# A LayerNorm tail in a recurrence-and-feed-forward layer: two groups of projection matmuls moved ahead of its column sums, two others under its row arithmetic

## The chip, the cores and the metric

One Trainium2 chip, the same program on 8 NeuronCores, each with its own 2048 tokens. The metric is the device time in microseconds of the slowest core. Before the change it was 1258.69 us (median of two runs, 1258.07 and 1259.30).

## The reference, cut to what matters

```python
x = L0_attn_x                                    # (2, 8192, 1024) f32
# layer 0: a diagonal recurrence over the tokens, then a quantised feed-forward
h = x @ W_in.T + b_in
s = s * decay + B_p * h_t ;  y_t = C_p * s       # scan over the sequence
out = LN(y @ W_out.T + b_out) * gamma + beta
x = layernorm(x + out)
Wq = clip(round(W / scale)) * scale              # per tensor, 8 bits, and LoRA terms
g = gelu(x @ Wq_fc.T + ...)                      # 1024 -> 4096
x = layernorm(x + g @ Wq_proj.T + ...)           # 4096 -> 1024
```

## The kernel before, in words

A core holds its activations with the features on the 128 partitions (8 chunks of 128) and 512 tokens along the free axis, a sub-block. First it quantises the two big weights and writes them to memory as bf16 (`prep_weight`). Then `emit_mega` runs twice (`ROUNDS`), each time over two sub-blocks, 0 and 1, of 512 tokens.

In a round, stages A, B, y and C make the recurrence half for both sub-blocks: the input matmul, the scan on VectorE, and the output matmul. `stage_D_head` (line 643) is the LayerNorm of that output, and `stage_D_tail` (line 660) that of the residual sum; the result is `sz`. `szb_cast` turns `sz` into the bf16 operand `sscr`.

The feed-forward of a sub-block has four quarters of its 4096 hidden features. `fc_quarter(q)` (line 680) makes eight groups, jj 0 to 7; a group is 8 accumulating matmuls of 128x512 into one bank of PSUM and one Gelu on ScalarE that empties it into `sG`. The banks go round in the order pA, pB, pW0, pW1 (`FCRING`), so jj 0 is in pA, jj 1 in pB, jj 2 and 3 in pW, jj 4 in pA again. `pj_half` (line 697) is the projection over two quarters: eight output chunks of 16 matmuls, emptied by ScalarE (first half, into `gaf`) or VectorE (second half).

`ln_stats` (line 473) is in every LayerNorm. VectorE or ScalarE makes the squares `gsq` and the bf16 copy `gob`. TensorE then makes the column sums, 16 matmuls with one output row each, into `pst0` (the profile writes pst). The row arithmetic follows on one row of 512: Square on ScalarE, a subtraction on VectorE, Ln and Exp on ScalarE, a product on VectorE. TensorE broadcasts the two rows to 128 partitions with matmuls into `pbc`, which ScalarE copies to `sab` and `smub`. Between the product and the first broadcast stands a hook: a piece of other TensorE work that the caller gives.

```python
            if mid_hook is not None:
                mid_hook()
            P.emit("t", "matmul", pbc[:], so1f[0:1, :], A_,
                   start=True, stop=True, reads=["so1f", "srow"], writes=["pbc"])
            P.emit("s", "copy", sab[:], pbc[:], reads=["pbc"], writes=["sab"])
```

The order of each engine's work is the order in which the Python code emits it; nothing reorders it. `Prog.emit` (lines 131 and 132 of the profile's rows lie in it) adds the semaphore waits from who wrote and read each key. The queues of DMA issues are those of SP (`"q"`) and POOL (`"g"`), in the same order of emission.

Around the change, the order is: `stage_D_head(1)` with projection chunks 0 and 1 of sub-block 0 in its hook, the other chunks of that first `pj_half`, then `stage_D_tail(1, 1)` with groups 0 and 1 of quarter 2 (weights in `gwin`, operand `sscr`, both of sub-block 0) in its hook. Then `prebias(0)` (line 739), eight ScalarE instructions that add a bias to `sz` of sub-block 0; the load of `gx1`, which lies where `sxt1` was, through SP; the rest of quarter 2; loads of `gx0` and `gwout`; and quarter 3, whose weights are in `s1`. In the profile's names gx stands for `gx0` and `gx1`, gb for `gb0` and `gb1`, s for `s1`, pW for the four banks `pW0` to `pW3`.

Of the kernel before, what the change touches and what calls it, by code (L numbers as in the profile page):

```python
# [164 lines left out]
def build_nc():  # L165
# [26 lines left out]
    with es:  # L192
# [331 lines left out]
        swin = sb("swin", [128, NCH, D], BF16)  # L524
# [15 lines left out]
        gwin = gat("gwin", [128, NCH, 1024], BF16, offset=addr(swin))  # L540
# [119 lines left out]
        def stage_D_tail(p, it, mid_hook=None):  # L660
            zsl = slice(it * TT, (it + 1) * TT)
            zkeys = [f"sz{it}_{c}" for c in range(NCH)]
            ln_stats(sxt2[p][:], [f"sxt{p}"], gsq, sstk[0:4], gob[:],
                     sstk[4:8], sq_eng="v", mid_hook=mid_hook)
            for h in range(2):
                cs = slice(4 * h, 4 * h + 4)
                hb = lambda ap2d: ap2d.rearrange(
                    "p (a n) -> p a n", a=1).broadcast_to([128, 4, TT])
                P.emit("v", "tensor_tensor", sz[:, cs, zsl], sxt2[p][:, cs, :],
                       hb(sab[:]), ALU.mult,  # L670
                       reads=[f"sxt{p}", "sab"], writes=zkeys[4 * h:4 * h + 4])
                P.emit("v", "tensor_tensor", sz[:, cs, zsl], sz[:, cs, zsl],
                       hb(smub[:]), ALU.subtract,
                       reads=zkeys[4 * h:4 * h + 4] + ["smub"],
                       writes=zkeys[4 * h:4 * h + 4])
# [4 lines left out]
        def fc_quarter(q, pieces, jjs=None):  # L680
            for jj in (range(8) if jjs is None else jjs):
                m = 8 * q + jj
                pX, pk = FCRING[m % 4]
                for k in range(NCH):
                    sl, ky, klo = next((s, y, lo) for (s, y, lo, hi) in pieces
                                       if lo <= k < hi)
                    P.emit("t", "matmul", pX[:],
                           sl[:, k - klo, jj * 128:(jj + 1) * 128],
                           sscr[:, k, :],
                           start=(k == 0), stop=(k == NCH - 1),  # L690
                           accum=(k > 0),
                           reads=[ky, f"sscr{k // 4}"], writes=[pk])
                P.emit("s", "activation", sG[:, m % 16, :], pX[:], AF.Gelu,
                       bias=sbfc[:, m:m + 1], scale=sscal[:, 1:2],
                       reads=[pk, "sbfc", "sscal"], writes=["sG"])

        def pj_half(sub, slotL, keyL, slotH, keyH, first, js=None,
                    emit_evac=True):
            zsl = slice(sub * TT, (sub + 1) * TT)
            for j in (range(NCH) if js is None else js):  # L700
                pX, pk = PJRING[j % 4]
                korder = (list(range(8, 16)) + list(range(8))) if first \
                    else list(range(16))
                for idx, k in enumerate(korder):
                    sl, ky = (slotL, keyL) if k < 8 else (slotH, keyH)
                    P.emit("t", "matmul", pX[:],
                           sl[:, k % 8, j * 128:(j + 1) * 128], sG[:, k, :],
                           start=(idx == 0), stop=(idx == 15),
                           accum=(idx > 0), reads=[ky, "sG"], writes=[pk])
                if emit_evac:  # L710
                    pj_evac(sub, j, first)
# [27 lines left out]
        def prebias(sub):  # L739
            zsl = slice(sub * TT, (sub + 1) * TT)  # L740
            for c in range(NCH):
                P.emit("s", "activation", sz[:, c, zsl], sz[:, c, zsl],
                       AF.Identity, bias=col(C_BPJ, c),
                       reads=[f"sz{sub}_{c}", "sv", "sscr0", "sscr1"],
                       writes=[f"sz{sub}_{c}"])
# [22 lines left out]
        def wload(eng, sem, dst, src, wkeys, hkeys):  # L768
            P.emit(eng, "dma_start", out=dst[:], in_=src,
                   reads=wkeys + hkeys, writes=hkeys, sem=sem)  # L770

        def emit_mega(r):
# [39 lines left out]
            if r == 0:  # L812
# [28 lines left out]
            pj_evac(0, 1, True)  # L841
            pj_half(0, gx0, "sxt0", gwout, "swout", first=True,
                    js=range(2, NCH))
            stage_D_tail(1, 1, mid_hook=lambda: fc_quarter(
                2, [(gwin, "swin", 0, 8)], jjs=[0, 1]))
            prebias(0)
            wload("q", "wd", gx1, wpj_d[:, 24:32, :], pjk[24:32],
                  ["sxt1"])
            fc_quarter(2, [(gwin, "swin", 0, 8)], jjs=range(2, 8))
            wload("q", "wd", gx0, wpj_d[:, 0:8, :], pjk[0:8], ["sxt0"])  # L850
            wload("g", "gd", gwout, wpj_d[:, 8:16, :], pjk[8:16],
                  ["swout"])
# [26 lines left out]
        for r in range(ROUNDS):  # L879
            emit_mega(r)  # L880
# [93 lines left out]
```

How the kernel before makes its waits and increments, by code:

```python
        def thunk(eng, wait_list=wait_list, drain=drain, method=method,  # L126
                  args=args, kwargs=kwargs, sem_h=sem_h, d=d):
            for s_h, v in wait_list:
                eng.wait_ge(s_h, v)
            if drain:
                eng.drain()
            ins = getattr(eng, method)(*args, **kwargs)
            ins.then_inc(sem_h, d)
# [8 lines left out]
            def thunk(eng, e=e, snap=snap):  # L142
                for o in snap:
                    if o != e and snap[o] > 0:
                        eng.wait_ge(self.sem[o], snap[o])
                eng.drain()
# [737 lines left out]
        def final_wait(eng, total_out=total_out):  # L884
            eng.wait_ge(P.sem["out"], total_out)
```

## Time and profile before

| | us |
|---|---|
| timed runs, device time of the slowest core | 1258.07, 1259.30 (median 1258.69) |
| the profiled execution, device time | 1259.71 |
| its span on core 0, the slowest | 1257.9 |
| its span on core 4, the fastest | 1244.7 |
| TensorE busy (of the span) | 777.7 (62%) |
| VectorE busy | 481.7 (38%) |
| ScalarE busy | 480.4 (38%) |
| granted TensorE clock, mean | 0.907 |

The span runs from the first to the last instruction of a core in the profiled execution; the device time of the same execution is 1.8 us more. In the rows PE is TensorE's matmuls, PEld its weight loads, DVE VectorE, ACT ScalarE, SPq the DMA issues of SP. Times are microseconds from the start of the span. The granted clock is a share of TensorE's full 2.4 GHz.

### The profile page before, as it was taken

Reading aid. Unit: us, or ns where it says so; the run is one execution under the profiler, and the core shown is the slowest. Engines: PE = TensorE matmul, PEld = TensorE weight load, DVE = VectorE, ACT = ScalarE, POOL = GpSimd, SP = SyncE. Lnnn points to the kernel's source line nnn. Section 1 sums busy time; section 2 is a strip of 40 time slices with the busy share of each in tenths; the row PEclk is TensorE's granted clock in tenths of the full one; section 3 lists DMA queues with packets and bytes.
Section 4 is the critical chain, followed back from the end, with each engine's and each line's share of the span. In section 5 each row is a group of like instructions: output and inputs, shape, how many; then the busy total and the mean of one; then the engine's idle time right before and its main releaser. Section 6 shows DMA issues by size and latency. Waiting matters only on the chain.

```text
span 1257.9 us, 9538 instructions; the slowest of 8 cores (1244.7 to 1257.9 us)
## 1 busy us (share of the span) xinstructions
PE 777.7 (62%) x3002; PEld 294.9 (23%) x3002; DVE 481.7 (38%) x428; ACT 480.4 (38%) x578; POOL 58.1 (5%) x93
## 2 busy tenths in 40 slices
PE   0010054045246576686999889669559689989982
PEld 0000000010012222232344334223113234433330
DVE  0560059845415616307322301375660542403033
ACT  0011299159626332341522352264234236041602
POOL 0001100012200000000000000010000000000000
PEclk9999999999998787687899899789669889999995
DMA  7943379712442330350451076043023315213201
GB/s 212 332 150 117 108 264 313 253 61 113 155 146 70 137 129 22 113 185 17 135 200 67 20 240 208 0 143 125 1 89 112 133 68 185 82 67 134 67 1 67
DMA packets 50580, 158.50 MB, mean 126 GB/s; under 512 B 2674, under 2 KB 2804, under 8 KB 48468
## 3 DMA queue, kind: packets, MB, share of 16 engines
q1 hardware_dynamic: 26980, 73.85, 17.5%
q0 software_dynamic: 18352, 73.57, 17.1%
q10 hardware_dynamic: 5200, 10.49, 2.5%
q8 instruction: 25, 0.41, 0.1%
q14 instruction: 23, 0.19, 0.0%
HBM read 128.70 MB, written 29.36 MB: 126 GB/s over the span
## 4 chain that ended last, share of the span: by engine, by line
PE 51%; DMA 17%; DVE 9%; ACT 9%; ACTq 6%; issue 5%; DVEq 2%; SPq 0%; POOLq 0%; POOL 0%
PE pW L132 24%; PE pA L132 11%; PE pB L132 10%; ACTq L131 5%; DMA wstg<-winT 5%; PE pst L132 3%; PE pbc L132 2%; DMA wstg<-woutT 2%; ACT gsq L132 2%; DMA wproje<-qbuf 2%; DVEq L131 2%; DVE sot L132 2%; DVE sstb L132 2%; DVE sxt L132 1%; DMA youtT<-gaf 1%
## 5 line engine op out<-in xcount | busy, mean ns | idle before, releaser
L132 DVE TENSOR_REDUCE samax<-wraw 128x1 f32<-128x1024 f32 (+1 forms) x40 | 74.4, 1859 | 43.5 <-DMA wraw<-wfcT 39.0
L132 DVE TENSOR_TENSOR pst<-pst,srow_ab 1x512 f32<-1x512 f32 x12 | 8.5, 705 | 207.2 <-PE pW L132 105.3
L132 PE MATMUL pW<-sbfA,swout 128*128 128x512 bf16 x256 | 68.2, 434 | 25.9 <-ACT sot L132 13.8
L132 PE MATMUL pA<-sbfA,swin 128*128 128x512 bf16 x160 | 45.5, 436 | 60.3 <-DMA swin<-wine 34.0
L132 DVE TENSOR_TENSOR gaf<-pW,gaf 128x512 f32<-128x512 f32 x16 | 11.1, 692 | 175.9 <-PE pW L132 175.9
L132 DVE TENSOR_SCALAR qbuf<-wraw 128x1024 bf16<-128x1024 f32 (+1 forms) x40 | 40.7, 1017 | 97.4 <-ACT wraw L132 71.5
L132 ACT ACTIVATE wraw<-wraw,sscal 128x1024 f32<-128x1024 f32 (+1 forms) x40 | 66.5, 1662 | 29.6 <-DVE sscal L132 29.6
L132 PE MATMUL pst<-sid,samax 128*1 128x128 f32 x2 | 0.7, 371 | 114.8 <-DVE samax L132 114.8
L132 ACT ACTIVATE sG<-pW,sbfc,sscal 128x512 bf16<-128x512 f32 x64 | 49.7, 777 | 54.0 <-PE pW L132 53.5
L132 PE MATMUL pbc<-srow_ab,so1f 1*128 1x512 f32 (+1 forms) x56 | 42.3, 843 | 42.7 <-DVE srow_ab L132 29.5
L132 ACT ACTIVATE wstgb<-wstg 128x1024 bf16<-128x1024 f32 x16 | 16.9, 1055 | 125.5 <-DMA wstg<-winT 79.6
L132 PE MATMUL pW<-sscr,s 128*128 128x512 bf16 x256 | 58.1, 380 | 0.4
L132 ACT ACTIVATE sG<-pA,sbfc,sscal 128x512 bf16<-128x512 f32 x32 | 24.9, 777 | 76.5 <-PE pA L132 76.1
L132 PE MATMUL pA<-sbfcTb,safcb 16*128 16x512 bf16 x11 | 6.6, 598 | 75.6 <-ACT abt L132 73.3
L132 DVE TENSOR_TENSOR_SCAN sstb<-sdecay,smcol,sut 128x512 f32<-128x512 f32 x32 | 41.0, 1283 | 32.0 <-ACT sut L132 31.7
L132 ACT CAST abt<-pW 128x512 bf16<-128x512 f32 x84 | 49.0, 584 | 4.9 <-DVE qbuf L132 0.4
L132 ACT ACTIVATE sot<-pW,sv 128x512 f32<-128x512 f32 x32 | 22.0, 687 | 72.0 <-PE pW L132 41.4
L132 PE MATMUL pst<-gsq,socd 128*1 128x512 bf16 x96 | 35.2, 533 | 21.3 <-ACT gsq L132 20.9
L132 PE MATMUL pW<-sG,gwout 128*128 128x512 bf16 x128 | 34.2, 415 | 21.7 <-ACT gaf L132 21.7
L132 PE MATMUL pW<-sG,gb 128*128 128x512 bf16 x192 | 43.4, 379 | 4.4 <-ACT sG L132 4.2
L132 PE MATMUL pst<-gob,socd 128*1 128x512 bf16 x96 | 36.5, 523 | 15.2 <-DVE gob L132 15.2
L132 DVE TENSOR_TENSOR qbuf<-abt,qbuf 128x1024 bf16<-128x1024 bf16 (+1 forms) x40 | 40.5, 1012 | 13.3 <-ACT abt L132 10.0
(133 smaller groups left out, 1361.4 us busy)
## 6 DMA issues: line engine op xcount, KB each, us to landing
wraw<-wfcT SPq DMA_DIRECT2D x4, 4096.0 KB, 39.5
s<-wfce SPq DMA_DIRECT2D x8, 2048.0 KB, 8.1
wraw<-wprojT SPq DMA_DIRECT2D x6, 2048.0 KB, 13.7
gx<-wproje SPq DMA_DIRECT2D x6, 2048.0 KB, 8.7
gb<-wproje POOLq DMA_DIRECT2D x6, 2048.0 KB, 10.8
wfce<-qbuf POOLq DMA_DIRECT2D x8, 1024.0 KB, 8.8
wproje<-qbuf POOLq DMA_DIRECT2D x32, 256.0 KB, 2.3
gwin<-wfce SPq DMA_DIRECT2D x4, 2048.0 KB, 8.5
```

The costliest lines, as they stand in the source:

```text
L131: eng.drain()
L132: ins = getattr(eng, method)(*args, **kwargs)
```

## The change

In both rounds groups 0 and 1 of quarter 2 are emitted ahead of `stage_D_tail(1, 1)`, thus ahead of its column sums, and groups 2 and 3 take their place in the hook. The call that follows begins at group 4. Every group is computed once, with the same banks, weights and operands.

```diff
--- before.py
+++ after.py
@@ -841,12 +841,13 @@
             pj_evac(0, 1, True)
             pj_half(0, gx0, "sxt0", gwout, "swout", first=True,
                     js=range(2, NCH))
+            fc_quarter(2, [(gwin, "swin", 0, 8)], jjs=[0, 1])
             stage_D_tail(1, 1, mid_hook=lambda: fc_quarter(
-                2, [(gwin, "swin", 0, 8)], jjs=[0, 1]))
+                2, [(gwin, "swin", 0, 8)], jjs=[2, 3]))
             prebias(0)
             wload("q", "wd", gx1, wpj_d[:, 24:32, :], pjk[24:32],
                   ["sxt1"])
-            fc_quarter(2, [(gwin, "swin", 0, 8)], jjs=range(2, 8))
+            fc_quarter(2, [(gwin, "swin", 0, 8)], jjs=range(4, 8))
             wload("q", "wd", gx0, wpj_d[:, 0:8, :], pjk[0:8], ["sxt0"])
             wload("g", "gd", gwout, wpj_d[:, 8:16, :], pjk[8:16],
                   ["swout"])
```

On TensorE, at the tail in round 0 and round 1 alike, before the change (first the end of the 16 column sums into pst; pA, pB and pW are groups of quarter 2, pbc the broadcasts):

```order
L132 MATMUL pB<-sG,gx_45 128x512 x8
...
L132 MATMUL pst<-gob,socd 1x512
L132 MATMUL pst<-gsq,socd 1x512
L132 MATMUL pA<-sscr,gwin 128x512 x8
L132 MATMUL pB<-sscr,gwin 128x512 x8
L132 MATMUL pbc<-srow_ab,so1f 128x512 x2
L132 MATMUL pW<-sscr,gwin 128x512 x16
L132 MATMUL pA<-sscr,gwin 128x512 x8
```

And with the change, on the same engine at the same place:

```order
L132 MATMUL pB<-sG,gx_45 128x512 x8
L132 MATMUL pA<-sscr,gwin 128x512 x8
L132 MATMUL pB<-sscr,gwin 128x512 x8
L132 MATMUL pst<-gob,socd 1x512
L132 MATMUL pst<-gsq,socd 1x512
...
L132 MATMUL pW<-sscr,gwin 128x512 x16
L132 MATMUL pbc<-srow_ab,so1f 128x512 x2
L132 MATMUL pA<-sscr,gwin 128x512 x8
```

The groups in pA and pB have gone from behind the sums to ahead of them, and the two in pW from behind the broadcasts to ahead of them.

On ScalarE at the tail, before the change (srow_ab from pst is the Square and Ln, srow_ab from srow_ab the Exp, sG a Gelu, sz from sz the eight of `prebias`):

```order
L132 COPY gaf<-pB 128x512
L132 ACTIVATE srow_ab<-pst 1x512 x2
L132 ACTIVATE srow_ab<-srow_ab 1x512
L132 ACTIVATE sG<-pA,sbfc,sscal 128x512
L132 ACTIVATE sG<-pB,sbfc,sscal 128x512
L132 COPY sab<-pbc 128x512
L132 COPY smub<-pbc 128x512
L132 ACTIVATE sz<-sz,sv 128x512 x8
L132 ACTIVATE sG<-pW,sbfc,sscal 128x512 x2
L132 ACTIVATE sG<-pA,sbfc,sscal 128x512
```

And with the change, ScalarE at the same place:

```order
L132 COPY gaf<-pB 128x512
L132 ACTIVATE sG<-pA,sbfc,sscal 128x512
L132 ACTIVATE sG<-pB,sbfc,sscal 128x512
L132 ACTIVATE srow_ab<-pst 1x512 x2
L132 ACTIVATE srow_ab<-srow_ab 1x512
L132 ACTIVATE sG<-pW,sbfc,sscal 128x512 x2
L132 COPY sab<-pbc 128x512
L132 COPY smub<-pbc 128x512
L132 ACTIVATE sz<-sz,sv 128x512 x8
L132 ACTIVATE sG<-pA,sbfc,sscal 128x512
```

Two Gelus now stand ahead of the Square, Ln and Exp, and the two that stood behind the eight of `prebias` are ahead of the copies.

## Rows read from the trace of the kernel before

**Rows 1.** Spans and granted clock by core, the slowest:

```profile
core 0: 1257.9 us, clock 0.907
```

**Rows 2.** The page's chain that ended last, shares of the span by engine:

```profile
PE 51%; DMA 17%; DVE 9%; ACT 9%; ACTq 6%; issue 5%; DVEq 2%; SPq 0%; POOLq 0%; POOL 0%
```

**Rows 3.** Timeline, TensorE, round 0's tail: start, us, instruction [idle before <- releaser]:

```profile
601.63 0.38 PE L132 MATMUL pst<-gob,socd 128*1 128x512 bf16 x1
...
603.93 1.90 PE L132 MATMUL pA<-sscr,gwin 128*128 128x512 bf16 x8
605.67 1.89 PE L132 MATMUL pB<-sscr,gwin 128*128 128x512 bf16 x8
607.91 1.09 PE L132 MATMUL pbc<-srow_ab,so1f 1*128 1x512 f32 x2 [0.35 <-DVE srow_ab L132]
610.58 2.06 PE L132 MATMUL pbc<-srow_ab,so1f 1*128 1x512 f32 x2 [1.58 <-ACT sab L132]
612.57 5.59 PE L132 MATMUL pW<-sscr,gwin 128*128 128x512 bf16 x16
618.00 1.89 PE L132 MATMUL pA<-sscr,gwin 128*128 128x512 bf16 x8
619.73 1.89 PE L132 MATMUL pB<-sscr,gwin 128*128 128x512 bf16 x8
621.72 3.62 PE L132 MATMUL pW<-sscr,gwin 128*128 128x512 bf16 x16
```

**Rows 4.** Timeline, ScalarE and VectorE at the same tail of round 0:

```profile
604.10 0.59 ACT L132 ACTIVATE srow_ab<-pst 1x512 f32<-1x512 f32 x1 [1.72 <-PE pst L132]
...
606.95 1.28 ACT L132 ACT_TABLE_LOAD   x1
607.08 0.68 DVE L132 TENSOR_TENSOR srow_ab<-pst,srow_ab 1x512 f32<-1x512 f32 x1 [1.59 <-ACT srow_ab L132]
...
608.24 0.78 ACT L132 ACTIVATE sG<-pA,sbfc,sscal 128x512 bf16<-128x512 f32 x1
...
609.78 0.58 ACT L132 COPY sab<-pbc 128x512 f32<-128x512 f32 x1
...
613.40 6.35 ACT L132 ACTIVATE sz<-sz,sv 128x512 f32<-128x512 f32 x8
```

**Rows 5.** Windows of that tail: stretch, length, each engine's busy us, PEclk, DMA, GB/s:

```profile
607.50:610.00 2.50, 1.15 (x3) 0.29 (x2) 0.26 (x1) 2.40 (x4) 0.00 (x0) 0.95 0.74 293
610.00:612.50 2.50, 1.92 (x2) 0.49 (x2) 2.04 (x1) 0.36 (x1) 0.00 (x0) 0.50 0.02 8
612.50:616.70 4.20, 4.20 (x11) 1.49 (x11) 3.49 (x3) 3.56 (x6) 0.00 (x0) 0.51 0.00 0
616.70:621.70 5.00, 4.92 (x23) 2.06 (x21) 3.55 (x2) 4.59 (x7) 0.00 (x0) 1.00 0.40 105
```

**Rows 6.** Timeline, the row arithmetic in the head of round 0:

```profile
558.02 0.59 ACT L132 ACTIVATE srow_ab<-pst 1x512 f32<-1x512 f32 x1 [4.17 <-PE pst L132]
...
559.52 1.28 ACT L132 ACT_TABLE_LOAD   x1 [0.92 <-DVE pst L132]
...
562.27 0.68 DVE L132 TENSOR_TENSOR srow_ab<-pst,srow_ab 1x512 f32<-1x512 f32 x1 [2.86 <-ACT srow_ab L132]
```

**Rows 7.** Timeline, the row arithmetic in the tail of round 1:

```profile
1027.42 0.59 ACT L132 ACTIVATE srow_ab<-pst 1x512 f32<-1x512 f32 x1 [1.72 <-PE pst L132]
1028.46 0.70 DVE L132 TENSOR_TENSOR pst<-pst,srow_ab 1x512 f32<-1x512 f32 x1 [13.29 <-PE pA L132]
...
1030.76 0.68 DVE L132 TENSOR_TENSOR srow_ab<-pst,srow_ab 1x512 f32<-1x512 f32 x1 [1.59 <-ACT srow_ab L132]
```

**Rows 8.** SP's issue of gx1 and gx0, the page's landing time, the first use:

```profile
618.04 9.71 SPq L132 DMA_DIRECT2D gx<-wproje  x2
...
gx<-wproje SPq DMA_DIRECT2D x6, 2048.0 KB, 8.7
...
642.49 1.89 PE L132 MATMUL pW<-sG,gx 128*128 128x512 bf16 x8
```

**Rows 9.** Timeline, ScalarE at the turn of the rounds:

```profile
821.14 3.62 ACT L132 ACTIVATE sbfA<-sxt 128x4096 bf16<-128x4096 f32 x1
```

## The prediction

> **What bounds the kernel now.** I read the spans first, then the chain of waits, then the order of time at the place of the change. The slowest core's span is 1257.9 us [rows 1]; the profiled execution took 1259.71 us, so 1.8 us lie around the span. The two timed runs have a median of 1258.69, 1.0 us less, so I work in differences and add them to 1258.69. In the chain that ended last TensorE holds 51%, DMA 17%, VectorE and ScalarE 9% each [rows 2]. So after the weights are prepared the kernel is a TensorE program with short interruptions, and a time is changed by what lengthens or shortens those. The change sits in one of them, once per round.
>
> In round 0 it looks like this. Behind the last matmul of the first projection half come the 16 column-sum matmuls into pst, from 601.63 [rows 3]. They have no wait left: their inputs were written long before. Then two groups of quarter 2 (jj 0 and 1: 8 matmuls into pA at 603.93, 8 into pB at 605.67) cover the row arithmetic on ScalarE and VectorE. The first broadcast matmul pair into pbc follows at 607.91, where TensorE had waited 0.35 us for VectorE. The second pair starts at 610.58 after another 1.58 us of waiting, now for ScalarE's sab. Then jj 2 and 3 (16 matmuls into pW) start at 612.57 [rows 3].
>
> On ScalarE and VectorE the row arithmetic takes from the Square at 604.10 to the end of VectorE's product, 607.08 + 0.68 = 607.76: 3.66 us. No table load lies in it, because ScalarE still has the table of Ln and Exp from the head; the load for Gelu comes only after Exp, at 606.95. It, two Gelus and the copy to sab then set the second pbc pair [rows 4].
>
> The last thing is the clock. From 607.5 to 610 it was granted at 0.95, from 610 to 612.5 at 0.50, from 612.5 to 616.7, where jj 2 and 3 run, at 0.51, and from 616.7 at 1.00 [rows 5]. So it fell to 1.2 GHz within the thin stretch from 607.4 to 612.57, which holds only the pbc pairs and the waits, and was back at 2.4 GHz behind some ten matmuls of the full work that follows.
>
> **The change, part by part.** No instruction is added or removed by the source. jj 0 and 1 move ahead of the 16 column sums, and jj 2 and 3 move ahead of the two pbc pairs.
>
> *jj 0 and 1 earlier.* They can start as soon as the projection is through: pA was copied out before, pB's copy runs during jj 0, the weights in gwin are old. They run at full clock on either side, 3.46 us for 16 (619.73 less 618.00 is 1.73 for 8 [rows 3]). So the column sums start 3.45 us later, and this is pure exchange. The exchange puts nothing over a wait, since the column sums had no wait to cover.
>
> *jj 2 and 3 earlier.* They take the place of jj 0 and 1 as the cover of the row arithmetic: again 16 matmuls, again 3.45 us. The cover is not longer than before.
>
> *ScalarE's order.* Here is the difference. The Gelus of jj 0 and 1 now stand ahead of the Square, Ln and Exp, and the Gelus of jj 2 and 3 behind them. So the engine goes to Gelu's table before the column sums, back to the table of Ln for the row arithmetic, and to Gelu's again: three loads for one. The first load and its two Gelus (1.28 + 0.8 + 0.8) lie beside the 3.45 us of jj 0 and 1 and the 2.3 us of column sums, and are done more than 1 us before the Square is due; price 0, and if that cover were gone at most the 1.28. The third replaces the one at 606.95, price 0. The second is new, and it stands inside the row arithmetic, for which TensorE waits.
>
> What such a load costs there is shown by the head of the same round, which has a Gelu before it: Square at 558.02, load of 1.28 at 559.52, product from 562.27 to 562.95, thus 4.93 us [rows 6]. Against 3.66 in the tail that is +1.27 us. In round 1 the tail took from 1027.42 to 1030.76 + 0.68 = 1031.44, 4.02 us, 0.36 more than in round 0, because VectorE began only 0.45 us after the Square was done [rows 7]. With 4.93 again the difference is +0.91. If that lag falls in round 1 again it is +1.27 there too, and if it falls in both rounds of the changed kernel, 0.36 comes on top of each 1.27. For less than 2.2 no row speaks; I allow 0.4 of scatter. Bounds for the two together: +1.8 to +3.3; I take 1.27 + 0.91 = +2.2.
>
> The Trainium skill, "ScalarE: Activation LUTs", section What ACT_TABLE_LOAD costs, states 1283 ns for the load and about 1380 ns of drain with it, 2.66 us for each switch. By that rule the two new loads on the path would give +5.3 us. The trace agrees with the load and does not show the drain: the load at 606.95 ends at 608.23 and the Gelu starts at 608.24 [rows 4].
>
> *The second pbc pair.* From the end of Exp to the sab copy stands what stood there before: a load, two Gelus, the copy. The Gelus' matmuls are done by then, as before. So it moves with the first, price 0.
>
> *The clock.* Until now the stretch with little work ran from about 607.4 to 612.57, 5.2 us; it becomes 6.4. The fall to 1.2 GHz came inside it before, so it comes again, and the 16 matmuls that pay for it are now jj 4 and 5 in place of jj 2 and 3: 5.43 us (612.57 to 618.00) in place of 3.45 [rows 3], on both sides. Price 0, bounds -3 and +1 per place: below, if the clock held (rival B), above, if some five more matmuls ran at half rate.
>
> *Behind it.* ScalarE goes from smub into eight biases of sz, 6.35 us [rows 4], and the Gelu of jj 4 stands behind them. Counted from the end of the second pbc pair it is done after some 7.9 us (before, that place was held by jj 2's: 613.40 + 6.35 less 612.57, and 0.8 for itself). TensorE needs it for the pA of quarter 3, after 5.43 us for jj 4 and 5 and 3.7 for jj 6 and 7 (as 618.00 to 621.72): 9.1 us. So there is cover of 1.2 us, price 0. SP's queue issues the load of gx1 at 618.04, behind VectorE's last use of sxt1, and that of gx0 within the same 9.71 us; a gx load lands in 8.7 us [rows 8]. VectorE's last use moves with sab and smub by 3.46 + 1.27, some 4.7 us, so gx1 is there by about 631.5, and its first use is at 642.49. Price 0. The POOL queue's load of gwout waits for the projection alone and does not move.
>
> *Does it reach the end?* The chain goes on in TensorE after the place, and at the turn of the rounds ScalarE goes without idle time from its last copy of round 0 to the cast of the next x at 821.14 [rows 9]. So what is late at 612 is late at the end. The sum: +2.2 us, 1258.69 + 2.2 = 1260.9; by the profiled execution 1259.71 + 2.2 = 1261.9. A measurement of this kernel can tell about 2%, 25 us, from no change: this is a tenth of that.
>
> **Rivals.**
> B, the clock holds. The column sums now have 16 full matmuls before and 16 behind them, and if thereby the pbc pairs still ran at 2.4 GHz, the second pair would take 1.1 in place of 2.06 us and the next 16 matmuls 3.45 in place of 5.43: 2.9 us back per place. TensorE would then come to quarter 3 at 3.45 + 3.7 = 7.2 us, 0.7 before ScalarE's 7.9, so 2.2 remain. With +1.27 and +0.91 against it: -2.2 us in all, 1256.5. Against it: the clock fell before the second pair when the thin stretch was shorter than it is now.
> C, the switch is dearer than its row: a stall of another load's length, 1.28 us, behind the new load in each round, 2.2 + 2.6 = +4.8, 1263.5. Against it stands the 0.01 us between load and Gelu. This is the case of the page named above.
> D, slower by more than 2%: after the longer thin stretch the clock does not return within jj 4 and 5 but stays at 1.2 GHz. Each further matmul costs 0.216 us more; 25.2 us over two places is reached with 58 of them per place, thus when it stays low through jj 6 and 7 (16) and 42 of quarter 3's 64. If it lasts to the end of quarter 3: 80 x 0.216 x 2 = 34.6, with 2.2 gives 1295.5. Against it: in this place the clock was back before jj 2 and 3 had ended [rows 5].
> E, the delay is swallowed later, or the change does nothing: 1258.7. For it: ScalarE and DMA take part in the chain. Against it: no idle time in rows 9, and no transfer close to its use in rows 8.
>
> **How the numbers follow.** Forecast 0.78; B 0.10; C 0.04; D 0.03; E 0.05. The likeliest gives 1260.9. The range 1256.5 to 1264.0 takes B, E and C in, with the bounds +1.8 to +3.3 and 0.6 us of scatter as in the two runs; only D is left out. Faster by over 2% needs 25 us that no case gives: 0.01. Slower by over 2% is D: 0.03. Within: 0.96.
>
> **What would show it.** Right: in the changed profile a table load of 1.28 us between the Square and Ln of the tail, once per round, so two more loads before Ln and two more before Gelu; about 4.9 us from Square to the end of the product; TensorE's wait before the first pbc pair at about 1.3 to 1.6 us in place of 0.35; the second pbc pair still at 0.50 granted clock and some ten matmuls of jj 4 and 5 at half rate. Wrong: a clock of 1.00 there (B), a gap behind the load (C), quarter 3 at half rate (D), a wait for sG before quarter 3's first group, or a turn of the rounds at which ScalarE idles (E).

## The result, and the profile after

The changed kernel takes 1263.78 us (median of 16 runs) against 1259.37 (15 runs of the kernel before, the two of the forecast among them): 4.4 us more. The ratio is 1.0037, with a 95% interval of 1.0024 to 1.0050, so it is slower by 3 to 6 us. The forecast was +2.2. The way was right and it is "within 2%", but the size is off by a factor of two. Executions in which a core's granted clock was below 0.9 are left out of all means below (a few at 0.89 are still in the ratios).

The spans of the profiled execution, of the changed kernel:

```profile
core 2: 1247.2 us, clock 0.912
core 3: 1258.7 us, clock 0.908
core 4: 1263.2 us, clock 0.908
```

Core 4 is the slowest and core 2 the fastest, 16 us apart; before, 13.2 lay between the ends. Here is TensorE at the tail of round 0 on core 4 (start, us, instruction, idle before and releaser), which answers to [rows 3]:

```profile
600.75 1.89 PE L132 MATMUL pB<-sG,gx 128*128 128x512 bf16 x8
602.74 1.90 PE L132 MATMUL pA<-sscr,gwin 128*128 128x512 bf16 x8
604.48 1.89 PE L132 MATMUL pB<-sscr,gwin 128*128 128x512 bf16 x8
...
608.83 3.40 PE L132 MATMUL pW<-sscr,gwin 128*128 128x512 bf16 x15 [0.16 <-issue]
613.85 1.09 PE L132 MATMUL pbc<-srow_ab,so1f 1*128 1x512 f32 x2 [1.63 <-DVE srow_ab L132]
616.52 1.12 PE L132 MATMUL pbc<-srow_ab,so1f 1*128 1x512 f32 x2 [1.58 <-ACT sab L132]
617.57 3.58 PE L132 MATMUL pA<-sscr,gwin 128*128 128x512 bf16 x8
620.94 1.94 PE L132 MATMUL pB<-sscr,gwin 128*128 128x512 bf16 x8
622.72 3.62 PE L132 MATMUL pW<-sscr,gwin 128*128 128x512 bf16 x15
626.44 1.90 PE L132 MATMUL pA<-sscr,s 128*128 128x512 bf16 x8
```

The wait before the first pbc pair is 1.63 us, where it was 0.35. The second pair waits 1.58 as before, but it runs in 1.12 us, at the full clock, and the clock falls only behind it. I measure a place from the last eight matmuls of the projection to the first group of quarter 3: here 626.44 - 600.75 = 25.69 us. ScalarE and VectorE at the same place, which answers to [rows 4]:

```profile
604.72 1.28 ACT L132 ACT_TABLE_LOAD   x1 [1.41 <-PE pA L132]
...
608.76 0.59 ACT L132 ACTIVATE srow_ab<-pst 1x512 f32<-1x512 f32 x1 [1.11 <-PE pst L132]
610.28 1.28 ACT L132 ACT_TABLE_LOAD   x1 [0.93 <-DVE pst L132]
611.57 0.59 ACT L132 ACTIVATE srow_ab<-pst 1x512 f32<-1x512 f32 x1
...
612.89 1.28 ACT L132 ACT_TABLE_LOAD   x1
...
613.03 0.68 DVE L132 TENSOR_TENSOR srow_ab<-pst,srow_ab 1x512 f32<-1x512 f32 x1 [2.87 <-ACT srow_ab L132]
...
618.39 6.35 ACT L132 ACTIVATE sz<-sz,sv 128x512 f32<-128x512 f32 x8
624.65 0.76 ACT L132 ACTIVATE sG<-pA,sbfc,sscal 128x512 bf16<-128x512 f32 x1
```

Three loads stand where one stood. The middle one lies between Square and Ln: from 608.76 to 613.71 are 4.95 us, where they were 3.66. All loads of the core, of the changed kernel (count, busy us and mean ns, idle before); the kernel before has 13:

```profile
L132 ACT ACT_TABLE_LOAD x17 | 21.8, 1283 | 24.7 <-DMA shm<-hmask 9.9 <-DVE pst L132 7.7 <-PE pA L132 7.0
```

The same place on core 3 is another one, though the instructions are the same:

```profile
609.48 1.65 PE L132 MATMUL pbc<-srow_ab,so1f 1*128 1x512 f32 x2 [1.63 <-DVE srow_ab L132]
612.15 2.06 PE L132 MATMUL pbc<-srow_ab,so1f 1*128 1x512 f32 x2 [1.02 <-ACT sab L132]
614.14 3.59 PE L132 MATMUL pA<-sscr,gwin 128*128 128x512 bf16 x8
617.53 3.17 PE L132 MATMUL pB<-sscr,gwin 128*128 128x512 bf16 x8
620.54 3.62 PE L132 MATMUL pW<-sscr,gwin 128*128 128x512 bf16 x16
624.26 1.90 PE L132 MATMUL pA<-sscr,s 128*128 128x512 bf16 x8
```

The granted clock by windows, which answers to [rows 5] (first core 3, from the first pbc pair and from group 4; then core 4, the same two stretches; PEclk is the third number from the end):

```profile
609.48:614.14 4.66, 3.64 (x4) 0.76 (x5) 2.11 (x1) 2.35 (x4) 0.00 (x0) 0.54 0.00 0
614.14:620.54 6.40, 6.40 (x17) 2.31 (x17) 5.59 (x4) 5.64 (x8) 0.00 (x0) 0.53 0.00 0
...
613.85:617.50 3.65, 2.07 (x4) 0.56 (x4) 1.10 (x1) 2.35 (x4) 0.00 (x0) 1.00 0.00 0
617.57:621.70 4.13, 4.13 (x13) 1.58 (x13) 4.04 (x3) 3.57 (x6) 0.00 (x0) 0.59 0.00 0
```

On core 3 the clock falls during the first pair and stays low through groups 4 and 5, and the place is 27.89 us long. In round 0 six of the eight cores take the short length (25.7) and two the long one (27.9), and what parts them is where the clock falls. In round 1 three take 26.0 and five 27.7, but there it falls in the second pair on all eight, and what parts them is when it comes back. First a long place of round 1 (core 0), then a short one (core 3); group 5, in pB, runs partly at half rate on the one and in full on the other:

```profile
1035.57 1.53 PE L132 MATMUL pbc<-srow_ab,so1f 1*128 1x512 f32 x2 [1.58 <-ACT sab L132]
1037.04 3.59 PE L132 MATMUL pA<-sscr,gwin 128*128 128x512 bf16 x8
1040.43 3.15 PE L132 MATMUL pB<-sscr,gwin 128*128 128x512 bf16 x8
...
1039.31 1.45 PE L132 MATMUL pbc<-srow_ab,so1f 1*128 1x512 f32 x2 [1.58 <-ACT sab L132]
1040.69 3.21 PE L132 MATMUL pA<-sscr,gwin 128*128 128x512 bf16 x8
1043.73 1.89 PE L132 MATMUL pB<-sscr,gwin 128*128 128x512 bf16 x8
```

Before, all sixteen places of the profile lay between 25.3 and 25.6. In the mean over the cores the places went from 25.41 to 26.24 in round 0 and from 25.58 to 27.06 in round 1, together +2.3 us.

The slowest core has short places in both rounds (25.70 and 26.01), so its time was not made there. From quarter 3's end in round 0 to the place in round 1, five of the eight cores need 382.4 to 382.5 us (before, all eight needed 382.3 to 382.5), the two with the long place of round 0 need 383.6, and core 4 needs 385.7 (from 641.76 to 1027.48). Nearly half of the 3.3 us above 382.4 lie in 32 matmuls of the output matmul of round 1; first core 4, then core 0 at the same place, whose stretch is 382.4:

```profile
915.49 9.99 PE L132 MATMUL pW<-sbfA,swout 128*128 128x512 bf16 x31 [6.88 <-ACT sot L132]
...
910.44 8.46 PE L132 MATMUL pW<-sbfA,swout 128*128 128x512 bf16 x32 [6.72 <-ACT sot L132]
```

The granted clock of this stretch is 0.70 on core 4 and 0.83 on core 0. I call the whole stretch "between" below.

### The profile page after: what moved, and what is told of

The parts are those of the page before. It is cut to its first block, busy times and chain, and to the rows that moved or that the text cites. A ratio compares the mean times of both kernels' runs of the same rounds, so it can differ in the third digit from the quotient of the medians.

```text
span 1263.2 us, 9481 instructions; the slowest of 8 cores (1247.2 to 1263.2 us)
## 1 busy us (share of the span) xinstructions
PE 774.4 (61%) x2945; PEld 295.0 (23%) x3002; DVE 481.7 (38%) x428; ACT 485.2 (38%) x582; POOL 57.9 (5%) x93
## 4 chain that ended last, share of the span: by engine, by line
PE 49%; DMA 18%; DVE 10%; ACT 9%; issue 5%; DVEq 4%; ACTq 4%; SPq 0%; POOL 0%; POOLq 0%
PE pW L132 22%; PE pA L132 11%; PE pB L132 10%; DMA wstg<-winT 5%; DVEq L131 4%; ACTq L131 4%; PE pst L132 3%; ACT gsq L132 2%; DMA wstg<-woutT 2%; PE pbc L132 2%; DMA swout<-woute 2%; DMA wproje<-qbuf 2%; DVE sot L132 2%; DVE sstb L132 2%; DVE samax L132 1%
## 5 line engine op out<-in xcount | busy, mean ns | idle before, releaser
L132 PE MATMUL pW<-sG,gx 128*128 128x512 bf16 x190 | 45.6, 381 | 0.1
```

Of the source, the lines that this page charges most:

```text
L132: ins = getattr(eng, method)(*args, **kwargs)
```

## The experiments

Each row below has the mean length of the two places, and of the stretch between them, over the eight cores of the kernel's profile. "Mean" and "slowest" are worked out from the spans of all cores that each timed execution lists: the mean over the eight cores, and the slowest core, both averaged over the executions, less the same of the kernel before in the same set of executions. For the first row the kernel before of the e1 to e4 runs stands in, 1252.65 and 1258.45 us. The two places of e8 and e11 hold other groups and are left empty.

| kernel | round 0 | round 1 | between | mean | slowest | ratio, 95% |
|---|---|---|---|---|---|---|
| before | 25.41 | 25.58 | 382.4 | | | |
| the change | 26.24 | 27.06 | 383.1 | +2.0 | +3.7 | 1.0037, 1.0024 to 1.0050 |
| e3_again | 26.23 | 27.06 | 383.5 | +2.5 | +4.6 | 1.0048, 1.0029 to 1.0067 |
| e10_again2 | 25.95 | 26.91 | 383.3 | +2.2 | +3.7 | 1.0028, 1.0010 to 1.0046 |
| e1_identity | 24.41 | 25.02 | 384.4 | -0.2 | +0.9 | 1.0022, 0.9999 to 1.0044 |
| e2_before_load | 26.18 | 28.00 | 384.8 | +3.7 | +4.8 | 1.0044, 1.0027 to 1.0060 |
| e7_round1 | 25.16 | 27.69 | 382.6 | +1.2 | +2.7 | 1.0018, 0.9990 to 1.0046 |
| e9_after_late_gelu | 24.76 | 25.05 | 383.3 | -0.7 | +0.2 | 1.0007, 0.9994 to 1.0020 |
| e6_before_spread | 25.39 | 25.57 | 382.8 | +0.7 | +3.0 | 1.0009, 0.9978 to 1.0040 |
| e4_between | 23.68 | 24.03 | 385.1 | +1.7 | +0.9 | 1.0007, 0.9992 to 1.0023 |
| e5_between_spread | 21.09 | 21.44 | 383.6 | -8.1 | -7.0 | 0.9939, 0.9909 to 0.9970 |
| e8_all | | | 384.6 | -8.7 | -8.2 | 0.9919, 0.9892 to 0.9946 |
| e11_all_order | | | 384.4 | -13.3 | -12.3 | 0.9901, 0.9881 to 0.9920 |

**e2_before_load: the load alone.**

```diff
-                    js=range(2, NCH))
+                    js=range(2, 7))
+            P.emit("s", "activation", samax[:, 0:1], sv[:, 0:1], AF.Gelu,
+                   reads=["sv"], writes=["samax"])
+            pj_half(0, gx0, "sxt0", gwout, "swout", first=True, js=[7])
```

> The kernel before with a one-column Gelu into an unused tile, ahead of the last copy out of the projection, so that the table of Ln has to be loaded again in the row arithmetic; nothing else is moved. Theory 1: Square to product 4.9 to 5.0 us, the first pbc pair 1.3 us later, the whole +1.8 to +3.3 us against the kernel before, thus about 1262. Theory 2: no more than +0.5 us. Theory 3: the stretch of the tail +1.3 per round in the mean over the cores, the time between 1260 and 1264.

ScalarE, VectorE and TensorE in e2's round 0:

```profile
603.71 0.59 ACT L132 ACTIVATE srow_ab<-pst 1x512 f32<-1x512 f32 x1 [1.72 <-PE pst L132]
...
605.22 1.28 ACT L132 ACT_TABLE_LOAD   x1 [0.93 <-DVE pst L132]
...
607.97 0.68 DVE L132 TENSOR_TENSOR srow_ab<-pst,srow_ab 1x512 f32<-1x512 f32 x1 [2.87 <-ACT srow_ab L132]
608.80 1.47 PE L132 MATMUL pbc<-srow_ab,so1f 1*128 1x512 f32 x2 [1.62 <-DVE srow_ab L132]
```

The row arithmetic is 603.71 to 608.65, 4.94 us, and TensorE waits 1.62. Nothing was moved, and the whole of the change's cost is there, in the slowest core (+4.8) and in the mean (+3.7), which is even more than the change's and above the +3.3 I had allowed. Theory 2 expected at most 0.5. The places grew by 0.8 and 2.4 for the same 1.28 us of load, and the stretch between them by 2.4.

**e1_identity: the order without the load.** The edit is against the changed kernel; it leaves out the Gelu of groups 0 and 1.

```diff
-            fc_quarter(2, [(gwin, "swin", 0, 8)], jjs=[0, 1])
+            fc_quarter(2, [(gwin, "swin", 0, 8)], jjs=[0, 1],
+                       fn=AF.Identity)
```

> The changed kernel with groups 0 and 1 of quarter 2 (sub-block 0) emptied by Identity in place of Gelu, so that ScalarE needs no Gelu table ahead of the row arithmetic; it leaves out the Gelu of these two groups. TensorE's order is that of the change. Theory 1 (the table load between Square and Ln is what costs): Square to the end of the product back at 3.7 us, TensorE's wait before the first pbc pair under 0.5 us, and 2 us or more of the change's cost gone: 1258 to 1260. Theory 2 (the new order on TensorE costs, through the clock and the small gaps between groups): the time stays at that of the change, about 1263. Theory 3 (the tail explains only about half, the rest is scatter between cores and executions): in the stretch from the squares of the tail to the cast the mean over the cores falls by 1 us or more per round, and the time of the slowest core by less than its interval.

TensorE's first pbc pair in e1:

```profile
614.88 1.09 PE L132 MATMUL pbc<-srow_ab,so1f 1*128 1x512 f32 x2 [0.34 <-DVE srow_ab L132]
```

The wait is back at 0.34 and the places are shorter than before the change (24.4 and 25.0). The mean over the cores is at before's (-0.2): what the two places are shorter by, 1.6 us, is lost again in the stretch between them, 2.0 us longer. The ratio alone, which goes by the slowest core, would leave it open: 1.0022, with 1 inside the interval.

**e9_after_late_gelu: the order with the real Gelus, but behind Exp.**

```diff
-            fc_quarter(2, [(gwin, "swin", 0, 8)], jjs=[0, 1])
+            fc_quarter(2, [(gwin, "swin", 0, 8)], jjs=[0, 1],
+                       emit_evac=False)
...
+            def hook1():
+                fc_quarter(2, [(gwin, "swin", 0, 8)], jjs=[2, 3],
+                           emit_evac=False)
...
+            def hook2():
+                fc_evac(2, 0)
+                fc_evac(2, 1)
```

`emit_evac=False` leaves out the Gelu, and `fc_evac` emits it by itself. The edit is against the changed kernel. `hook1` stands in the place of the old hook, `hook2` behind the copy to sab; the Gelus of 2 and 3 come behind the copy to smub, and the biases are spread as in e6 below.

> TensorE's order of the change (groups 0 and 1 ahead of the column sums, 2 and 3 ahead of the first pbc pair), with all four Gelus behind Exp and the copy to sab, and the biases spread as in e6: the real Gelus, but no table load in the row arithmetic. Theory 1: Square to product 3.7 and 4.0 us, TensorE's wait before the first pair under 0.5 us; the change's own order costs nothing without the load, so the mean over the cores is that of before or up to 4 us less, but more than e5's by its 1 us and more of waiting before the second pair. Theory 2 (the order on TensorE costs): mean 2 us above before.

With the Gelus behind Exp the row arithmetic is 3.66 and 4.02 us again, and the cost is gone: mean -0.7, slowest +0.2. So TensorE's new order costs nothing that can be told in the sum; what costs is where it puts two Gelus on ScalarE. The waits behind the first pair are not those of the change, though: the second pair waits 0.90 us in place of 1.58, since the copy to sab now comes ahead of the Gelus, and group 4 waits another 0.90 us for the Gelu of group 0 (core 0).

**e3_again and e10_again2: the change twice more.**

> The changed kernel once more, beside the others on one chip. Theory 1: 2 to 3 us above the kernel before in the mean of the cores' spans. Theory 2: the same. Theory 3: the mean over the cores' spans is 2 to 3 us above that of before, while the slowest core may be anything from 1 to 6 us above.

> The changed kernel a third time, for its cores. Theory 4: mean over the cores' spans 2.0 to 2.9 us above before (1252.7), slowest core 3.5 to 5 us above; the standard deviation over the eight cores 4.3 to 4.6 against 3.7. If the slowest core's difference came instead from every core alike, mean and slowest core would both be 4 to 5 above.

Mean +2.5 and +2.2, slowest +4.6 and +3.7. The standard deviation over the eight cores of an execution is 4.4 to 4.5 us in the three sets of the change and 3.4 to 4.0 in the sets of the kernel before. Over the three profiles, 5 of 24 places are long in round 0 and 14 of 24 in round 1. One core of the 24 is long in both rounds: core 4 of e3, the slowest there. In e10 the slowest (core 0) is short in both and needs 385.6 us between the places, as core 4 did above. Such a stretch of over 385 us stands on 5 of the 24 cores; it stands on none of the eight of the kernel before and on one of the eight of e6, whose order at the place is that of before. These are too few to say whether the change makes it more frequent.

**e7_round1: the change in one round.**

```diff
+            if r == 1:
+                fc_quarter(2, [(gwin, "swin", 0, 8)], jjs=[0, 1])
...
+                2, [(gwin, "swin", 0, 8)], jjs=[2 * r, 2 * r + 1]))
...
```

> The change made in round 1 only. Theory 1 (a fixed price per place: the table load in the row arithmetic, +1.28 us before the first pbc pair, plus a small gap of 0.27 us): round 0 as before on every core, round 1's place longer by 1 to 2 us in the mean of the cores; mean of the cores' spans +1 to +1.8, half of the whole change. Theory 4 (the rest of the +4.4 is that the place takes one of two lengths, by where the clock falls, and the slowest of eight cores collects the long ones): in round 1 some cores at about 26.0 and some at 27.7 us, the spread over the cores up, and the slowest core above before by more than the mean is.

Mean +1.2, half of the whole, as theory 1 had it. Theory 4 missed here: all eight cores took the long place in round 1, 27.7 us, and yet the slowest core rose by more (+2.7) than the mean. And one core took 23.3 us in round 0, whose code is that of the kernel before: its clock held too over the second pair (1.12 us). That core then needed 384.2 us between the places where the others needed 382.3 to 382.4, so 1.8 of the 2.1 us were lost again.

**e4_between: groups 2 and 3 between the pbc pairs.**

```diff
             P.emit("s", "copy", sab[:], pbc[:], reads=["pbc"], writes=["sab"])
+            if mid_hook2 is not None:
+                mid_hook2()
...
+            def hook2():
+                fc_quarter(2, [(gwin, "swin", 0, 8)], jjs=[2, 3],
+                           emit_evac=False)
+                fc_evac(2, 0)
+                fc_evac(2, 1)
```

> The kernel before with groups 2 and 3 of quarter 2 put between the two pbc pairs of the tail, the copy to sab directly behind Exp, the Gelus of groups 0 and 1 behind it, and those of 2 and 3 behind the copy to smub. Theory 1: no load in the row arithmetic (3.7 us), and TensorE's wait of 1.58 us before the second pair is gone: 1.6 us per place, and up to 3 more per place where the clock then holds; 1250 to 1256. Theory 2: the second pair and the groups behind it run at half rate all the same, -3 us at most. Theory 3: as theory 1, read from the cores' mean.

The places were shorter by 1.7 and 1.6 us, but the kernel was not faster. TensorE and ScalarE in e4, at the start of quarter 3:

```profile
611.24 6.35 ACT L132 ACTIVATE sz<-sz,sv 128x512 f32<-128x512 f32 x8
...
617.50 0.76 ACT L132 ACTIVATE sG<-pA,sbfc,sscal 128x512 bf16<-128x512 f32 x1
...
618.48 3.43 PE L132 MATMUL pA<-sscr,s 128*128 128x512 bf16 x8 [2.70 <-ACT sG L132]
```

TensorE had come early and waited 2.70 us for the Gelu behind the eight biases, and the first group of quarter 3 (3.43 us for 8) then ran at the low clock. All of my theories had left that queue out. The wait is counted in the places. Behind it quarter 3 took 1.3 us more per round than before, and the stretch between the places 2.7 us more, together more than what had been won; why the stretch between grows is open.

**e6_before_spread and e5_between_spread: the biases out of the way.**

```diff
-            prebias(0)
...
-            fc_quarter(3, [(s1, "s1", 0, 8)])
+            for jj in range(8):
+                fc_quarter(3, [(s1, "s1", 0, 8)], jjs=[jj])
+                prebias(0, [jj])
```

> The kernel before with the eight biases of sz spread over quarter 3, one behind each Gelu, in place of all eight ahead of the Gelus of groups 2 to 7. A control for the next two. Theory 1: ScalarE's backlog cost nothing before, so the time is that of before, within 1 us. Theory 4: the same mean; the spread is as before.

> e4_between with the biases spread as in e6. Theory 1 with a backlog of ScalarE (in e4 TensorE waited 2.7 us for the Gelu of group 4 at the start of quarter 3, and what had been won at the place was lost again): that wait is gone, and the mean over the cores falls by 2.5 to 4 us against before: slowest core 1255 to 1258. Theory 5 (what is won at one place is lost elsewhere whatever ScalarE does, through the clock): mean within 1 us of before.

In the kernel before the spread biases change nothing that can be told (1.0009, 0.9978 to 1.0040). With e4's order they give 8.1 us in the mean against before, twice what I had expected, and the clock no longer falls at the place: the wait of 1.58 us, 0.95 us of the second pair and some 2 us of groups at half rate are gone together, 4.3 and 4.1 us of the two places. TensorE in e5:

```profile
606.45 1.09 PE L132 MATMUL pbc<-srow_ab,so1f 1*128 1x512 f32 x2 [0.35 <-DVE srow_ab L132]
...
611.21 1.12 PE L132 MATMUL pbc<-srow_ab,so1f 1*128 1x512 f32 x2
...
619.45 1.90 PE L132 MATMUL pA<-sscr,s 128*128 128x512 bf16 x8
```

No wait stands before the second pair, and all eight cores have the same length to 0.02 us. The granted clock over the places of core 4 is 1.00 in both rounds.

**e8_all and e11_all_order: work in the head's wait.** Groups 2 and 3 go into the head, where TensorE waits 8.7 us for gaf, and groups 6 and 7, in pW2 and pW3, between the pbc pairs. e11 also moves the Gelus of 4 and 5 ahead of those of 3, 6 and 7.

```diff
-                    js=range(2, NCH))
...
+                    js=[2, 3])
+            fc_quarter(2, [(gwin, "swin", 0, 8)], jjs=[2, 3],
+                       emit_evac=False)
+            pj_half(0, gx0, "sxt0", gwout, "swout", first=True,
+                    js=range(4, NCH))
...
```

> e5 with groups 2 and 3 of quarter 2 put into the head's wait, where TensorE stands idle for 8.7 us until VectorE frees gaf, and groups 6 and 7, in two banks of the projection, between the pbc pairs of the tail. Theory 1: another 3.45 us per round off the wait, in all 9 to 11 us less than before, 1249 to 1252. Theory 5: less than half of it, since the clock falls in what is left of the wait.

> e8 with the Gelus of groups 4 and 5 moved ahead of those of 3, 6 and 7, since TensorE waited 1.64 us at the start of quarter 3 for the Gelu of group 4. Theory 1 (that backlog ate what the head's wait gave): the wait is gone, another 1.5 to 3.3 us over the two rounds below e8, mean over the cores 1241 to 1242.5, slowest core 1247 to 1250.5. Theory 5 (the clock takes what is won): within 1 us of e8.

e8's wait in the head and its wait at quarter 3:

```profile
584.52 3.57 PE L132 MATMUL pW<-sG,gwout 128*128 128x512 bf16 x8 [5.18 <-ACT gaf L132]
...
617.85 1.90 PE L132 MATMUL pA<-sscr,s 128*128 128x512 bf16 x8 [1.64 <-ACT sG L132]
```

The head's wait fell to 5.18 us from 8.66 in e5, yet e8 is at -8.7 where e5 was at -8.1, so the 9 to 11 us expected were missed. A new wait for ScalarE took 1.64 us per round. In round 1 the second pbc pair also came 6.4 us behind the first, against 4.8 in round 0. Between the pairs stand the 16 matmuls of groups 6 and 7, and in round 1 the clock fell in them (0.68 granted, where it was 1.00 in round 0):

```profile
607.80 3.63 PE L132 MATMUL pW<-sscr,gwin 128*128 128x512 bf16 x16
...
1028.08 5.31 PE L132 MATMUL pW<-sscr,gwin 128*128 128x512 bf16 x16
```

In e11 quarter 3 starts without a wait, and the kernel takes 1248.15 us against 1260.95: 1% less than before, and the fastest of all. Its mean (five executions, on another chip) is 4.6 us lower than e8's, each against its own kernel before, where I had expected at most 3.3.

## Why the prediction was off in size

Two steps failed. The clock was given "price 0", and it gave back up to 1.3 us or took up to 0.9 us more per place, by core. And the sum for one core was added to the time of the slowest of eight as if "what is late at 612 is late at the end" held for that core. The sum itself, +2.2, is what the mean core lost, by terms that cancel; the slowest core lost 3.7 to 4.6.

*The load in the row arithmetic: right.* Where it stands, 1.28 us, without a drain behind it; e2 gives the cost without the order and e1 and e9 the order without the cost. This also decides rival C and the drain of about 1380 ns that the Trainium skill ("ScalarE: Activation LUTs", What ACT_TABLE_LOAD costs) states with it: the load at 610.28 ends at 611.56, and Ln starts at 611.57.

*"With 4.93 again the difference is +0.91": mis-sized.* Round 1's tail took 5.29 us, since VectorE's lag of 0.45 fell again on every core of every kernel. So it is +1.28 in both rounds, 0.37 more. I had the bound and took the wrong side.

*Small gaps: left out.* The column sums now start behind a second gap of 0.27 us between groups. One more such gap lies between the cast of quarter 3's end and the squares of the next LayerNorm (57.67 to 57.95 us in both rounds), and quarter 3 itself has one less (15.59 to 15.32 us on every core). That is 0.28 per round, 0.6 us in all. Why it comes once in four groups is open.

*"The clock ... Price 0": the first step that failed.* The load and the gap are 1.55 us per place. The short places grew by only 0.3 and 0.4, so the clock gave back 1.1 to 1.3 us, which is rival B in part; the long ones grew by 2.5 and 2.1, so it took 0.6 to 0.9 us more. The mean of it is -0.7 in round 0 and -0.1 in round 1. No place costs what I forecast for one: +1.27 and +0.91 lie between the two lengths. The bounds I gave, -3 and +1 per place, held but for one place of e10 (28.19 us, 0.1 beyond).

*From one core to the slowest of eight: the second step that failed.* All my working was on one core. The terms above add up to +2.4 for the mean core (2.2 + 0.4 + 0.6 - 0.8). The executions have it at +2.0 to +2.5, around my +2.2, which was right by luck: the load and the gaps cost 1.0 us more than I had, and the clock gave back 0.8. The slowest core came out at +3.7 to +4.6. A core that is long in both rounds is 4.6 us behind before at the places alone, one that is short in both 0.7, but the places don't make the time of the last core. Between the slowest cores of the two profiles (core 0 before, core 4 after) are 5.3 us. Of these 0.8 lie at the places, 0.9 before the first place, and 3.3 in the stretch between the places. That the spread over the cores rose, from 3.4 to 4.0 us to 4.4 to 4.5, is shown; that the lengths of the places make it is not. Worked out from their shares they add 1.2 us of deviation, which takes 3.7 to only 3.9. The spread of the others goes from 3.0 us (e4) over 4.0 (e9) and 4.4 (e1) to 5.1 (e2), and it is 4.9 in e11, whose places have one length on all cores. So what moved the slowest core by more than the mean lies for the most part outside the places, and its cause stays open.

*What held:* the cover of ScalarE's backlog (needed by 626.44, done at 625.41; I had 1.2 us), no wait for gx, four more loads, D not seen, and of E no idle time of ScalarE at the turn of the rounds.

## What to carry to other kernels

Moving matmuls on TensorE moves the activations that empty them on ScalarE, and a Gelu that gets in front of Ln and Exp cost a table load of 1.28 us on the path here, however well its matmuls were placed. Where a kernel runs on eight cores, read a place on all of them, and the stretches that the edit does not touch too: the mean core lost what the terms at the place say, and the slowest core of the profile lost most of its time elsewhere. And before filling a wait of TensorE, count what ScalarE has queued at the next use of each bank: e4 was no faster than the kernel before, and the same order with eight biases moved is 8.1 us below it in the mean.

## What the runs showed of the hardware that I had not expected

In round 0 the same instructions took 25.7 or 27.9 us, by whether the clock still stood at 1.00 over the second pbc pair (1.12 us) or had fallen during the first (1.65 us, and 2.06 for the second). In round 1 they took 26.0 or 27.7 us, by whether it was back for group 5 (1.89 us) or not yet (3.15 us). With e5's order, in which no wait of TensorE at the place is longer than 0.70 us, it did not fall there on any core. One core that won 2.1 us through the clock at a place (23.3 in place of 25.4 us, in e7) lost 1.8 of it again between the places. VectorE began its subtraction 0.1 us after ScalarE's Square in round 0 and 0.45 us after it in round 1, in every kernel and on every core of the profiles; the cause is open.
